# Attention values times output weights in 128-row blocks, six DMAs for one, and an expert load moved forward

## The chip, the cores and the metric

The kernel runs on one core of a Trainium2 chip. The metric is the device time of one execution in microseconds (us). Its engines are TensorE (PE, with PEld for its weight loads), VectorE (DVE), ScalarE (ACT), GpSimd (POOL) and SyncE (SP, which here only issues DMAs). ACT issues DMAs too, on a queue of its own. Each engine runs its instructions in order and waits on semaphores for the others.

## The reference

The program is two transformer layers on x of 4 batches x 512 tokens x 128 features, with a context of 4 x 77 rows of 128 features. All data are fp32.

```python
x = x + xattn(layernorm(x), ctx, ctx)       # 16 heads of 64, relative positions, softmax over 77 keys, Wo, residual, layer norm
x = x + ffn(layernorm(x))                   # quantized SiLU-gated FFN, 512 inner
h = einsum('eth,efh->etf', layernorm(x), ctx); x = x + einsum('etf,efh->eth', gelu(h), ctx)
x = x + moe(layernorm(x))                   # router, top 2 of 8 experts of 256 hidden
```

Inside xattn the part that the change touches is

```python
out = einsum('bijn,bjdn->bidn', attn, hv)   # probabilities times values, per head n
out = (out * hw).reshape(B, L, 64 * 16) @ Wo + residual
```

which the kernel computes as probabilities times (values times the head's part of Wo). The rows j of (values times Wo) are 77 for each batch and head, 128 features wide.

In the FFN, an activation row is scaled with `scale = 127 / clip(max|x|, 1e-5)`, rounded, and scaled back.

## The kernel before, in words

The 2048 tokens are 16 tiles of 128 (t), in 4 groups of 4 (g = batch). One hand-written list of steps, ORDER (L69), gives every engine the order of its work: each engine walks the list and emits its own part of each step, if it has one, with the semaphore waits that the part needs. So a step's place in the list is its place in the queue of each engine that it uses. The steps, by their names in the list:

- hk, ka, hv: projections of the context to keys and values, each in two halves, copied out of PSUM by ACT (first half) and DVE (second half). hv and hk use full 128 rows of the weights, ka 64 rows a head.
- vo (L998, eight steps): values times Wo. Each step fills two PSUM banks; each bank holds 77 rows (one batch) times 4 heads times 128 features, four fp32 products of 64 rows contraction (two instructions each). The banks are copied to `vo`, in SBUF, by ACT and DVE (L289).
- vw (L518): ACT issues one DMA that writes `vo` to `scratch` in HBM. vi (L346): SP waits for it (`vo_out`) and reads back a batch's values as rows of (head, key), b = 0 and 1 early, b = 2 and 3 when pv has freed a buffer.
- ha, hb, bd (64 units), rd: queries times the position table. A bd unit is copied by ACT and DVE to one of nine band buffers, SP writes it out (L362), and rd (L366) reads it back skewed. A band buffer is used again only when its write has landed.
- c (L1079): scores of a tile, three pieces; DVE adds the positions (L813). mx, ex, nm: softmax, where mx and nm are DVE reductions followed by wide POOL instructions (L450, L454) and ex is ACT's exponential. pt, pu (L1106): transposes; pv (L1121): probabilities times values, 20 instructions.
- ya to yn, fs to fd: residual, layer norm, quantized FFN by groups (fi, L848: scales of a group) and tiles (fg, L859: gated product and its scale).
- gs, gx, gn, gh, go, rs, rx, rn, rh, rl, rw, rb: cross product with the context (gh has the gelu, L662; go, L1181, is the product after it) and the router.
- sp (two steps): the first expert weights `ew1` are split in a high part (ACT, L652) and a low part (POOL, L473). m (L1218): 16 first products a group, of three instructions; n (L1237): 8 second products a group with `ew2`. m0.0 is the first m step.

SP walks its part of the list and then runs what is written behind it: the small late loads, `ew2` after all scores (`c_done`, because it lies over the keys), then `ew1`, then the stores of the output. ACT's sp (L651) waits for `in_experts`, which both expert loads feed.

```python
sp.wait_ge(c_done, 3 * T)
load(ew2, "ew2", in_experts)

sp.wait_ge(bd_done, UNITS)
load(ew1, "ew1", in_experts)
```

Of the kernel before, what the change touches and what calls it, by code (L numbers as in the profile page):

```python
# [82 lines left out]
def build(nc, d, out):  # L83
    ctx = ExitStack()
    with ctx:
# [61 lines left out]
        def view(a, n):  # L147
# [12 lines left out]
        vo = view(RW[0:J, :], D)  # L160
# [58 lines left out]
        in_r, in_a, in_wq, in_ctx, in_wv, in_wk, in_wo, in_ffn, in_small, in_first, in_const, in_mask, in_late, in_experts = (  # L219
            sem(f"in_{n}") for n in ("r", "a", "wq", "ctx", "wv", "wk", "wo", "ffn", "small", "first", "const", "mask", "late", "experts"))  # L220
# [105 lines left out]
        with nc.Block() as block:  # L326
            @block.sync
            def _(sp):
# [55 lines left out]

                load(ctxT2, "ctxT", in_late)
# [16 lines left out]
            def _(pool):  # L402
# [88 lines left out]
            def _(act):  # L491
# [220 lines left out]
            def _(dve):  # L712
# [135 lines left out]
                def fi_step(g):  # L848
# [3 lines left out]
                    link(nc.vector.tensor_scalar(am[:, s], am[:, s], 1e-5, None, ALU.max))  # L852
                    link(nc.vector.reciprocal(inv[:, s], am[:, s]))
                    nc.vector.tensor_scalar(inv[:, s], inv[:, s], 127.0, None, ALU.mult).then_inc(xi_done, 1)
                    for k in range(2):
                        last = nc.vector.tensor_scalar(dq[:, k, s], am[:, s], wmean[:, k:k + 1], 1.0 / 127.0, ALU.mult, ALU.mult)
                    last.then_inc(dq_done, 1)

                def fg_step(t):  # L859
# [6 lines left out]
                    link(nc.vector.tensor_scalar(hm[:, one], hm[:, one], 1e-5, None, ALU.max))  # L866
                    link(nc.vector.reciprocal(hinv[:, one], hm[:, one]))
                    nc.vector.tensor_scalar(hinv[:, one], hinv[:, one], 127.0, None, ALU.mult).then_inc(hs_done, 1)
                    nc.vector.tensor_scalar(hdq[:, one], hm[:, one], wmean[:, 2:3], 1.0 / 127.0, ALU.mult, ALU.mult)
# [83 lines left out]
            def _(pe):  # L953
# [44 lines left out]
                def vo_step(n):  # L998
# [317 lines left out]
```

## Time and profile before

| | |
|---|---|
| median of 3 runs | 383.34 us (382.96 to 384.02) |
| profiled execution, its own time | 383.52 us |
| its span, first to last instruction | 381.6 us |
| mean granted clock of TensorE in it | 0.989 |
| busy: PE, DVE, ACT, POOL | 359.5, 246.7, 246.6, 139.1 us |

Busy time is the union of an engine's instructions; matmuls overlap in it, so a busy PE need not be at its peak. A granted clock of 1.00 is TensorE's upper level (2.4 GHz), 0.50 the lower (1.2 GHz).

### The profile page before, as it was taken

The numbers are of one execution on the slowest core, as the hardware profiler recorded it, in microseconds if no ns is written. First come the engines' busy times: TensorE is split into PE (matmuls) and PEld (weight loads), VectorE is DVE, ScalarE is ACT, GpSimd is POOL, SyncE is SP. The second block draws the span as 40 slices with busy tenths as digits, with TensorE's granted clock in tenths as the row PEclk, the third lists the DMA queues.
The fourth block names the chain that finished last, engine by engine and source line by source line (L and its number), as shares of the span: only waits on it lengthen the run. The fifth ranks groups of instructions, "written<-read, shape, count | busy, mean of one in ns | idle before, by whom it ended". The sixth has DMA issues, their size and how long they took to land.

```text
span 381.6 us, 10534 instructions
## 1 busy us (share of the span) xinstructions
PE 359.5 (94%) x4033; PEld 267.7 (70%) x4042; DVE 246.7 (65%) x740; ACT 246.6 (65%) x513; POOL 139.1 (36%) x138
## 2 busy tenths in 40 slices
PE   8899999999999999999977599899999999999996
PEld 7554456845557684687554479787888888898795
DVE  1754444458688787888899386859765865454244
ACT  1457665553367775777874788789987895565630
POOL 0550000004276788654666586625321120021000
PEclk9999999999999999999999699999999999999999
DMA  8953579779997566289605000000000000000000
GB/s 267 367 168 122 184 169 178 183 191 255 240 287 185 139 161 138 76 195 199 142 0 202 20 1 3 0 2 1 2 30 0 2 1 2 27 3 2 28 0 29
DMA packets 58229, 40.06 MB, mean 105 GB/s; under 512 B 36693, under 2 KB 55517, under 8 KB 57924
## 3 DMA queue, kind: packets, MB, share of 16 engines
q1 hardware_dynamic: 51480, 34.79, 34.9%
q10 hardware_dynamic: 6699, 4.60, 4.1%
q8 instruction: 33, 0.54, 0.7%
q14 instruction: 17, 0.13, 0.1%
HBM read 21.65 MB, written 17.73 MB: 103 GB/s over the span
## 4 chain that ended last, share of the span: by engine, by line
PE 82%; DVE 6%; ACT 5%; DMA 3%; issue 2%; DVEq 0%; SPq 0%; ACTq 0%
PE ps L1250 14%; PE ps L1052 9%; PE ps L1090 8%; PE ps L1128 8%; PE ps L1036 4%; PE ps L1030 4%; PE ps L1233 4%; PE ps L1112 4%; PE ps L1235 3%; PE ps L1234 3%; PE ps L1006 3%; PE ps L995 3%; PE ps L1092 2%; DMA RP<-in_ew 2%; PE ps L1154 2%
## 5 line engine op out<-in xcount | busy, mean ns | idle before, releaser
L450 POOL TENSOR_TENSOR RS<-RS,mx 128x1232 f32<-128x1232 f32 x16 | 35.9, 2249 | 80.2 <-DVE mx L819 80.2
L1250 PEld LDWEIGHTS ps<-RE,RP 128*128 128x128 f32 x512 | 60.6, 192 | 3.3 <-issue 1.6
L1250 PE MATMUL ps<-RE,RP 128*128 128x128 f32 x512 | 61.8, 275 | 0.1
L701 ACT ACTIVATE RP<-ps,RL 128x512 f32<-128x512 f32 x64 | 43.7, 685 | 20.6 <-PE ps L1235 20.1
L940 DVE SCALAR_TENSOR_TENSOR x<-ps,RL,x 128x128 f32<-128x128 f32 x128 | 36.0, 343 | 29.7 <-PE ps L1250 28.1
L1090 PE MATMUL ps<-keysA,qT 128*128 128x512 f32 (+1 forms) x96 | 43.2, 531 | 1.4 <-DVE RS L813 1.4
L454 POOL TENSOR_TENSOR RS<-RS,fac 128x1232 f32<-128x1232 f32 x16 | 36.0, 2249 | 18.0 <-DVE fac L829 17.4
L1128 PE MATMUL ps<-outV,RT 128*128 128x128 f32 (+1 forms) x320 | 38.8, 276 | 0.9 <-DVE x L873 0.9
L1128 PEld LDWEIGHTS ps<-outV,RT 128*128 128x128 f32 (+1 forms) x320 | 37.2, 192 | 3.0 <-issue 1.8
L1052 PEld LDWEIGHTS ps<-RP 64*32 64x32 f32 x2048 | 24.5, 106 | 19.4 <-issue 17.5
L1052 PE MATMUL ps<-RP 64*32 64x108 f32 x2048 | 37.2, 259 | 0.4 <-issue 0.2
L813 DVE TENSOR_TENSOR RS<-ps,RS 128x512 f32<-128x512 f32 (+1 forms) x48 | 26.6, 581 | 13.9 <-PE ps L1092 13.6
L1233 PE MATMUL ps<-tsplit,ew_hi 128*128 128x512 f32 x64 | 31.0, 484 | 0.4 <-ACT RP L701 0.3
L414 POOL TENSOR_SCALAR negm<-mv 128x4 f32<-128x4 f32 x16 | 3.9, 243 | 74.8 <-DVE mv L730 74.6
L1090 PEld LDWEIGHTS ps<-keysA,qT 128*128 128x128 f32 x96 | 16.0, 189 | 19.1 <-DVE RS L813 9.8
L548 ACT COPY RP<-ps 128x216 f32<-128x216 f32 x64 | 21.8, 340 | 11.7 <-PE ps L1052 11.1
L1112 PE MATMUL ps<-ident,RS 128*128 128x128 f32 (+1 forms) x160 | 24.1, 283 | 2.0 <-ACT RT L571 1.2
L1235 PE MATMUL ps<-tsplit,ew_lo 128*128 128x512 f32 x64 | 25.2, 394 | 0.0
L1234 PE MATMUL ps<-tsplit,ew_hi 128*128 128x512 f32 x64 | 25.1, 393 | 0.0
L1112 PEld LDWEIGHTS ps<-ident,RS 128*128 128x128 f32 (+1 forms) x160 | 18.7, 143 | 7.5 <-issue 5.3
L824 DVE TENSOR_REDUCE sm<-RS 128x16 f32<-128x1232 f32 x16 | 22.8, 1425 | 0.1
L819 DVE TENSOR_REDUCE mx<-RS 128x16 f32<-128x1232 f32 x16 | 22.6, 1430 | 0.2
(152 smaller groups left out, 687.9 us busy)
## 6 DMA issues: line engine op xcount, KB each, us to landing
skew_scratch<-RP SPq DMA_DIRECT2D x64, 216.0 KB, 3.8
RS<-skew_scratch SPq DMA_DIRECT2D x64, 154.0 KB, 4.3
vo_scratch<-RW ACTq DMA_DIRECT2D x1, 2464.0 KB
outV<-vo_scratch SPq DMA_DIRECT2D x4, 576.0 KB, 4.9
x<-in_x SPq DMA_DIRECT2D x4, 256.0 KB, 9.5
RE<-in_ew SPq DMA_DIRECT2D x1, 1024.0 KB, 4.8
RP<-in_ew SPq DMA_DIRECT2D x1, 1024.0 KB, 6.9
out<-x SPq DMA_DIRECT2D x4, 256.0 KB, 2.1
```

The source lines that it names most:

```text
L450: nc.gpsimd.tensor_tensor(s_heads(t), s_heads(t), wide(mx, t), ALU.subtract).then_inc(sm_sub, 1)
L454: nc.gpsimd.tensor_tensor(s_heads(t), s_heads(t), wide(fac, t), ALU.mult).then_inc(sm_norm, 1)
L701: nc.scalar.activation(ehT[:, k, :], ps[:, e1_bank(g, k), :], ACT.Silu, bias=eb1[:, k:k + 1]).then_inc(eh_done, 1)
L940: last = nc.vector.scalar_tensor_tensor(x[:, t, :], ps[:, e2_bank(g, e), D * k:D * k + D], weights(g)[:, k, e:e + 1], x[:, t, :], ALU.mult ...
L1052: last = nc.tensor.matmul(ps[ROWS * h:ROWS * h + ROWS, band_bank(u, side), WIN * i:WIN * i + WIN], hqr[half, (pair + i) % HQR, P * m + ROW ...
L1090: nc.tensor.matmul(ps[:, 4 + k % 2, 0:n], qT[:, t, :], keysG[:, t // GT, s:s + n], start=True, stop=False)
L1112: last = nc.tensor.transpose(ps[0:KROWS[kk], 4 + j % 2, P * m:P * m + P], s_tile(t)[:, P * kk:P * kk + KROWS[kk]], ident[:, :])
L1128: last = nc.tensor.matmul(ps[:, 7, 0:D], pT[0:KROWS[kk], t % 2, kk, :], values[0:KROWS[kk], kk, t // GT % VR, :], start=(kk == 0), stop=(k ...
L1233: nc.tensor.matmul(ps[:, e1_bank(g, k), :], hi, t_hi, start=True, stop=False)
L1234: nc.tensor.matmul(ps[:, e1_bank(g, k), :], hi, t_lo, start=False, stop=False)
L1235: nc.tensor.matmul(ps[:, e1_bank(g, k), :], lo, t_hi, start=False, stop=True).then_inc(e1_done, 1)
L1250: last = nc.tensor.matmul(ps[:, e2_bank(g, e), D * k:D * k + D], ehT[:, 2 * e + i, P * k:P * k + P], ew2[:, 2 * e + i, :], start=(i == 0), ...
```

## The change: blocks of 128 rows, six transfers, an earlier load

The rows of (values times Wo) are computed over the 308 rows of all batches together, in chunks of 128, 128 and 52, instead of four times 77. That makes six vo steps of the eight. `vo` in SBUF now has the chunk as its second dimension. One DMA to `scratch` becomes six, one for each overlap of a chunk with a batch (77, 51, 26, 77, 25 and 52 rows); vi waits for all of them. `ew1` is loaded behind SP's part of the list, ahead of the small late loads, and has a semaphore apart from `ew2`'s. In fi and fg the clamp and the division by 127 become one instruction, so that the multiplication by 127 goes; the following products lose their factor. ORDER is written anew.

```diff
+VCH = -(-BJ // P)
+VROWS = [min(P, BJ - P * c) for c in range(VCH)]
+VO_PARTS = [(b, c, max(J * b, P * c), min(J * b + J, P * c + P)) for b in range(B) for c in range(VCH)
+            if max(J * b, P * c) < min(J * b + J, P * c + P)]
...
-        vo = view(RW[0:J, :], D)
+        vo = view(RW[:, 0:VCH * NH * D], NH * D).rearrange("p c (n m) -> p c n m", m=D)
...
-                b, k = divmod(j, 4)
-                return copy(vo[:, b * NH:b * NH + NH, :][:, same_half(k), :], view(bank[0:J, :], D))
+                c, k = divmod(j, 4)
+                rows = slice(0, VROWS[c])
+                return copy(vo[rows, c, same_half(k), :], view(bank[rows, :], D))
...
-                        sp.wait_ge(vo_out, 16)
+                        sp.wait_ge(vo_out, 16 * len(VO_PARTS))
...
+                sp.wait_ge(bd_done, UNITS)
+                load(ew1, "ew1", in_ew1)
                 load(ctxT2, "ctxT", in_late)
                 load(ctxJ[0:J], "ctxJ", in_late)
...
                 sp.wait_ge(c_done, 3 * T)
-                load(ew2, "ew2", in_experts)
-
-                sp.wait_ge(bd_done, UNITS)
-                load(ew1, "ew1", in_experts)
+                load(ew2, "ew2", in_ew2)
...
                     pool.wait_ge(sp_hi, i + 1)
+                    pool.wait_ge(c_done, 3 * T)
...
-                def vw_step(_):
-
-                    act.wait_ge(two_act, all_of("vo"))
-                    act.wait_ge(two_dve, all_of("vo"))
-                    act.dma_start(scratch.rearrange("b n j m -> j (b n) m"), vo).then_inc(vo_out, 16)
+                def vw_step(k):
+
+                    b, c, lo, hi = VO_PARTS[k]
+                    copied = max(two["vo", 2 * c], two["vo", 2 * c + 1]) + 1
+                    act.wait_ge(two_act, copied)
+                    act.wait_ge(two_dve, copied)
+                    act.dma_start(scratch[b, :, lo - J * b:hi - J * b, :].rearrange("n j m -> j n m"), vo[lo - P * c:hi - P * c, c, :, :]).then_inc(vo_out, 16)
...
-                    act.wait_ge(in_experts, 16 * 2)
+                    act.wait_ge(in_ew1, 16)
...
-                    link(nc.vector.tensor_scalar(am[:, s], am[:, s], 1e-5, None, ALU.max))
-                    link(nc.vector.reciprocal(inv[:, s], am[:, s]))
-                    nc.vector.tensor_scalar(inv[:, s], inv[:, s], 127.0, None, ALU.mult).then_inc(xi_done, 1)
+                    link(nc.vector.tensor_scalar(am[:, s], am[:, s], 1e-5, 1.0 / 127.0, ALU.max, ALU.mult))
+                    nc.vector.reciprocal(inv[:, s], am[:, s]).then_inc(xi_done, 1)
...
-                        b, k = divmod(2 * n + i, 4)
+                        c, k = divmod(2 * n + i, 4)
                         for m, h in enumerate(range(NH)[same_half(k)]):
-                            last = nc.tensor.matmul(ps[0:J, turn_bank("vo", n, i), D * m:D * m + D], hvT[halfrows(h), h // 2, J * b:J * b + J],
+                            last = nc.tensor.matmul(ps[0:VROWS[c], turn_bank("vo", n, i), D * m:D * m + D], hvT[halfrows(h), h // 2, P * c:P * c + VROWS[c]],
                                                     wo[halfrows(h), h // 2, :], start=True, stop=True)
...
                     pe.wait_ge(eh_done, g * ECH + 2 * e + 2)
+                    if (g, e) == (0, 0):
+                        pe.wait_ge(in_ew2, 16)
```

The fg step's scale changes as fi's does. The list before, around vo and vw, and from c14 to m0.0:

```
vo0 ws0 hb7 ha7 vo1 rd2 bd24 vo2 bd25 rd3 vo3 bd26 vo4 bd27 vo5 bd28 vo6 bd29 vo7 bd30 bd31 qw0 rd4 ha8 vw0 hb8 ha9 bd32 hb9 bd33 c0 mx0 rd5 bd34 bd35 rd6 c1 vi0 vi1 mx1 ha10 ex0 c2 bd36 c3
...
c14 mx14 gx0 c15 fq1 mx15 nm11 ex14 nm12 gn0 sp0 ex15 gh0 pv10 pt11 go0 rs0 nm13 xb2 pu11 fg4 pt12 rx0 pu12 pv11 vi3 fg5 rn0 pt13 nm14 pv12 fh4 ya2 m0.0
```

and after:

```
vo0 bd23 ms0 vo1 bd24 vw0 vo2 bd25 vo3 bd26 vo4 vo5 vw1 rd3 qw0 hb7 bd27 ha7 vw2 hb8 bd28 ha8 bd29 c0 bd30 bd31 mx0 c1 vw3 mx1 rd4 ha9 ex0 c2 vw4 nm0 bd32 bd33 ex1 rd5 hb9 c3 vw5 bd34 rd6 vi0 vi1 c4
...
c14 fd3 rd15 gs0 fs1 pu9 ex13 pt10 pv9 mx14 pu10 gx0 fn1 nm11 ex14 c15 sp0 fi1 pt11 gn0 mx15 pu11 nm12 fx1 pv10 ex15 nm13 gh0 pv11 vi3 pt12 go0 rs0 pu12 nm14 pt13 pu13 nm15 fq1 pv12 rx0 fg4 rn0 pt14 fh4 ya2 pv13 xb2 fg5 pu14 rh0 yx2 m0.0
```

## Rows read from the trace of the kernel before

**Rows 1.** Busy time by stage: stretch, then length, busy us (instructions), granted clock.

```profile
57.00:79.00 22.00, 21.76 (x431) 16.44 (x429) 9.29 (x15) 11.17 (x26) 0.00 (x0) 1.00 0.77 169
...
161.00:200.40 39.40, 35.34 (x301) 26.33 (x295) 34.83 (x92) 31.19 (x68) 22.54 (x22) 1.00 0.66 136
200.40:227.30 26.90, 19.61 (x123) 15.80 (x123) 18.54 (x41) 18.46 (x37) 18.94 (x14) 0.87 0.21 79
227.30:280.20 52.90, 50.18 (x366) 42.59 (x368) 40.20 (x162) 45.12 (x91) 25.93 (x34) 1.00 0.00 1
280.20:377.80 97.60, 97.30 (x684) 85.39 (x684) 52.25 (x229) 60.59 (x100) 11.90 (x20) 1.00 0.03 9
```

**Rows 2.** Timeline of 188 to 232: start, length, engine, instruction, [idle before and releaser].

```profile
204.13 0.43 SPq L330 DMA_DIRECT2D RP<-in_ew  x1
...
211.04 1.04 ACT L652 CAST ew_hi<-RP 128x1024 fp32r<-128x1024 f32 x1 [4.60 <-DMA RP<-in_ew]
...
212.62 2.34 POOL L473 TENSOR_TENSOR ew_lo<-RP,ew_hi 128x1024 fp32r<-128x1024 f32 x1
...
215.17 2.08 PE L1185 MATMUL ps<-RL 77*128 77x128 f32 x8 [3.72 <-ACT RL L662]
...
217.04 0.64 PE L1112 MATMUL ps<-ident,RS 128*128 128x128 f32 x2
...
220.81 0.41 PE L1112 MATMUL ps<-ident,RS 128*128 128x128 f32 x2 [0.88 <-ACT RT L571]
```

**Rows 3.** Busy time in two stretches around that (PE, PEld, DVE, ACT, POOL, clock).

```profile
190.00:204.00 14.00, 11.36 (x62) 6.96 (x61) 13.17 (x28) 8.98 (x21) 8.52 (x8) 1.00 0.00 0
...
215.20:219.40 4.20, 3.98 (x17) 3.64 (x19) 1.97 (x10) 2.88 (x6) 0.00 (x0) 0.50 0.00 0
```

**Rows 4.** The chain that ended last: start, us, what.

```profile
27.80 0.53 PE ps L1052 x32
...
29.39 0.72 PE ps L1017 x4
...
57.80 1.23 PE ps L995 x4
...
75.70 1.53 PE ps L1006 x16
...
221.23 2.23 PE ps L1128 x20
...
300.47 0.89 PE ps L1185 x8
```

**Rows 5.** Instruction groups by form: busy us, mean ns, idle before.

```profile
L289 DVE COPY RW<-ps 77x512 f32<-77x512 f32 x8 | 5.5, 687 | 10.4 <-PE ps L1006 10.4
```

**Rows 6.** Timeline: vw's DMA, c3, vi0, the next band write, pv0, vi3.

```profile
80.17 0.32 ACTq L522 DMA_DIRECT2D vo_scratch<-RW  x1
...
94.89 1.13 PE L1090 MATMUL ps<-keysA,qT 128*128 128x512 f32 x2
...
101.01 0.39 SPq L354 DMA_DIRECT2D outV<-vo_scratch  x1
...
105.80 3.52 SPq L362 DMA_DIRECT2D skew_scratch<-RP  x6
...
119.31 1.94 PE L1128 MATMUL ps<-outV,RT 128*128 128x128 f32 x15
...
181.70 1.87 SPq L355 DMA_DIRECT2D outV<-vo_scratch  x1
```

**Rows 7.** The page's DMA issues: count, KB each, median us to landing.

```profile
skew_scratch<-RP SPq DMA_DIRECT2D x64, 216.0 KB, 3.8
...
RP<-in_ew SPq DMA_DIRECT2D x1, 1024.0 KB, 6.9
```

**Rows 8.** Timeline of DVE and POOL, 192 to 200.

```profile
195.07 1.91 DVE L854 TENSOR_SCALAR inv<-inv 128x4 f32<-128x4 f32 x1
...
192.50 4.46 POOL L450 TENSOR_TENSOR RS<-RS,mx 128x1232 f32<-128x1232 f32 x2 [1.73 <-DVE mx L819]
```

More of the change, by code:

```diff
@@ new lines @@
+hk0 qs1 hb0 ha0 hb1 bd0 bd1 hk1 ha1 hk2 wt0 bd2 bd3 hk3 bd4 bd5 ha2 hb2 qn1 qs2 bd6 bd7 hb3 ws0 ka0 bd8 bd9 ka1 ha3 bd10 ka2 bd11 bd12 ka3 bd13 ka4 bd14 ka5 bd15 ka6 ha4 ka7 hb4 qs3 rd0 hv0 bd16 ha5 bd17 hb5 rd1 qn2 bd18 bd19 hv1 bd20 hv2 hv3 ha6 rd2 bd21 hb6 qn3 bd22 vo0 bd23 ms0 vo1 bd24 vw0 vo2 bd25 vo3 bd26 vo4 vo5 vw1 rd3 qw0 hb7 bd27 ha7 vw2 hb8 bd28 ha8 bd29 c0 bd30 bd31 mx0 c1 vw3 mx1 rd4 ha9 ex0 c2 vw4 nm0 bd32 bd33 ex1 rd5 hb9 c3 vw5 bd34 rd6 vi0 vi1 c4 mx2 bd35 pt0 hb10 bd36 ex2 bd37 nm1 ha10 bd38 c5 bd39 mx3 pu0 bd40 ha11 bd41 nm2 pt1 ex3 bd42 bd43 c6 hb11 rd7 mx4 mx5 pu1 ha12 nm3 hb12 bd44 bd45 pv0 bd46 pt2 pv1 pu2 bd47 mx6 ex4 rd8 pt3 rd9 pv2 bd48 bd49 hb13 nm4 bd50 ex5 xb0 c7 bd51 pu3 rd10 ha13 ex6 mx7 nm5 nm6 pt4 ex7 pv3 pu4 bd52 bd53 ha14 ya0 c8 hb14 nm7 rd11 bd54 yx0 bd55 c9 yn0 mx8 hb15 mx9 pt5 bd56 pu5 bd57 c10 fs0 bd58 mx10 ex8 bd59 ha15 ex9 pv4 pt6 nm8 bd60 fn0 bd61 c11 fi0 bd62 nm9 pu6 bd63 fx0 pv5 ex10 rd12 pt7 nm10 fq0 pv6 pu7 mx11 fg0 pt8 pv7 vi2 fg1 fh0 pu8 ya1 rd13 ft0 xb1 fg2 fh1 pv8 fh2 yx1 c12 ft1 mx12 fd0 fg3 pt9 ft2 fh3 yn1 fd1 ex11 c13 fd2 ft3 rd14 ex12 mx13 c14 fd3 rd15 gs0 fs1 pu9 ex13 pt10 pv9 mx14 pu10 gx0 fn1 nm11 ex14 c15 sp0 fi1 pt11 gn0 mx15 pu11 nm12 fx1 pv10 ex15 nm13 gh0 pv11 vi3 pt12 go0 rs0 pu12 nm14 pt13 pu13 nm15 fq1 pv12 rx0 fg4 rn0 pt14 fh4 ya2 pv13 xb2 fg5 pu14 rh0 yx2 m0.0 rl0 ft4 pv14 fh5 m0.1 pt15 yn2 rw0 fs2 m0.2 fd4 fg6 pu15 rb0 fn2 m0.3 n0.0 fh6 ft5 fi2 fg7 m0.4 fx2 pv15 ya3 ft6 m0.5 n0.1 sp1 fd5 fq2 m0.6 fg8 fh7 m0.7 ft7 fd6 fh8 xb3 m0.8 fd7 yx3 gs1 n0.2 m0.9 fg9 yn3 ft8 m0.10 n0.3 gx1 fs3 m0.11 fg10 fd8 gn1 fh9 m0.12 gh1 fh10 n0.4 m0.13 go1 rs1 ft9 n0.5 fg11 ft10 m0.14 n0.6 rx1 m0.15 fh11 fd9 rn1 fd10 n0.7 fn3 rh1 fi3 m1.0 m1.1 ft11 m1.2 fx3 m1.3 rl1 m1.4 fd11 fq3 m1.5 m1.6 rw1 gs2 fg12 m1.7 m1.8 rb1 gx2 n1.0 m1.9 n1.1 fh12 gn2 fg13 m1.10 gh2 m1.11 n1.2 go2 m1.12 ft12 fh13 rs2 fg14 m1.13 n1.3 m1.14 ft13 fd12 rx2 n1.4 fg15 m1.15 rn2 n1.5 rh2 fh14 fd13 m2.0 rl2 m2.1 ft14 n1.6 fh15 m2.2 fd14 ft15 m2.3 m2.4 rw2 fd15 gs3 m2.5 m2.6 rb2 m2.7 gx3 n1.7 m2.8 n2.0 m2.9 m2.10 gn3 m2.11 m2.12 gh3 n2.1 m2.13 go3 m2.14 rs3 rx3 n2.2 n2.3 n2.4 n2.5 rn3 n2.6 m2.15 rh3 m3.0 m3.1 rl3 m3.2 m3.3 n2.7 m3.4 m3.5 m3.6 m3.7 rw3 m3.8 m3.9 rb3 m3.10 m3.11 n3.0 m3.12 n3.1 m3.13 m3.14 n3.2 m3.15 n3.3 n3.4 n3.5 n3.6 n3.7
@@ L218, in build @@
         in_x = [sem(f"in_x{g}") for g in range(GROUPS)]
-        in_r, in_a, in_wq, in_ctx, in_wv, in_wk, in_wo, in_ffn, in_small, in_first, in_const, in_mask, in_late, in_experts = (
-            sem(f"in_{n}") for n in ("r", "a", "wq", "ctx", "wv", "wk", "wo", "ffn", "small", "first", "const", "mask", "late", "experts"))
+        in_r, in_a, in_wq, in_ctx, in_wv, in_wk, in_wo, in_ffn, in_small, in_first, in_const, in_mask, in_late, in_ew1, in_ew2 = (
+            sem(f"in_{n}") for n in ("r", "a", "wq", "ctx", "wv", "wk", "wo", "ffn", "small", "first", "const", "mask", "late", "ew1", "ew2"))
         pe_job, act_job, dve_job = sem("pe_job"), sem("act_job"), sem("dve_job")
@@ L599, in gx_step @@
                     if g == 0:
-                        act.wait_ge(vo_out, 16)
+                        act.wait_ge(vo_out, 16 * len(VO_PARTS))
                     else:
@@ L851, in fi_step @@
                     link(nc.vector.tensor_reduce(out=am[:, s], in_=xf, axis=AX.X, op=ALU.max, apply_absolute_value=True))
-                    link(nc.vector.tensor_scalar(am[:, s], am[:, s], 1e-5, None, ALU.max))
-                    link(nc.vector.reciprocal(inv[:, s], am[:, s]))
-                    nc.vector.tensor_scalar(inv[:, s], inv[:, s], 127.0, None, ALU.mult).then_inc(xi_done, 1)
+                    link(nc.vector.tensor_scalar(am[:, s], am[:, s], 1e-5, 1.0 / 127.0, ALU.max, ALU.mult))
+                    nc.vector.reciprocal(inv[:, s], am[:, s]).then_inc(xi_done, 1)
                     for k in range(2):
-                        last = nc.vector.tensor_scalar(dq[:, k, s], am[:, s], wmean[:, k:k + 1], 1.0 / 127.0, ALU.mult, ALU.mult)
+                        last = nc.vector.tensor_scalar(dq[:, k, s], am[:, s], wmean[:, k:k + 1], None, ALU.mult)
                     last.then_inc(dq_done, 1)
@@ L865, in fg_step @@
                     link(nc.vector.tensor_reduce(out=hm[:, one], in_=h, axis=AX.X, op=ALU.max, apply_absolute_value=True))
[L866 to L869, printed above, removed]
+                    link(nc.vector.tensor_scalar(hm[:, one], hm[:, one], 1e-5, 1.0 / 127.0, ALU.max, ALU.mult))
+                    nc.vector.reciprocal(hinv[:, one], hm[:, one]).then_inc(hs_done, 1)
+                    nc.vector.tensor_scalar(hdq[:, one], hm[:, one], wmean[:, 2:3], None, ALU.mult)
                 def fd_step(t):
```

1 line of the change is left out of this document (removed).

## The prediction

> **What bounds the kernel now.** I read the span cut at the first multiplications of the steps that matter, and then the order of events inside the one poor stretch. By stage TensorE (PE) is busy 21.76 of 22.00 us in the stretch of the vo steps and 97.30 of 97.60 from the second group of experts (m1.0) to its last multiplication, but 35.34 of 39.40 between c11 and c15, 19.61 of 26.90 between c15 and the first expert multiplication, m0.0, and 50.18 of 52.90 from there to m1.0 [rows 1]. So two things can shorten the run: PE work taken out of a full stage, and PE idleness taken out of 161 to 280 us. From m1.0 on both orders hold the same PE steps (one, fd10, is taken ahead of it), so what is gained before m1.0 should come through whole, and nothing is gained behind it.
>
> In the poor stretch, look at PE's longest wait. It starts go0 at 215.17 after 3.72 us without work, waiting for ScalarE's gelu (L662), so it was free at 211.45. ScalarE (ACT) came to the gelu late because it had stood 4.60 us in sp0 (L652), until 211.04, for the first expert weights, ew1. SyncE (SP) issued that load only at 204.13, behind a wait for the last score multiplication [rows 2]. The granted clock was 0.50 from 215.2 to 219.4 [rows 3]: it fell in the gap. Ahead of it, from 190 to 204, VectorE (DVE) is the full engine, 13.17 of 14.00 us, and PE has 11.36 [rows 3].
>
> **The change, part by part.**
>
> *Fewer vo steps.* Eight steps of 16 instructions become six. In its full stage a vo step takes 1.53 us of PE and is followed at once by the next step [rows 4]: 2 x 1.53 = 3.06 us. The output grows from 77 to 128 rows (52 in the last chunk), while the moving operand keeps its 128 columns. Is a wider product dearer? No row shows it. Products with all 128 rows and columns of the stationary operand run 20 in 2.23 us, 0.11 each against 1.53/16 = 0.096 here [rows 4]; at that price six steps cost 96 x 0.11 = 10.6 us against 12.24, a gain of 1.6. But vo uses half of the rows, each half by turns, and the ka step, which does so with 128 columns, runs 4 instructions of 308 columns in 0.72 us where the same with full rows (hv) takes 1.23 [rows 4]. The halves overlap at that width too, so I take 3.06; bounds 1.6 and 3.06. Two copies out of PSUM go from ACT and two from DVE, 0.69 us each on DVE [rows 5]; both engines are about half idle there (9.29 and 11.17 of 22.00 [rows 1]): nothing; without that cover 1.4.
>
> *Six DMAs for one.* Each costs ACT an issue, 0.32 us for the one seen [rows 6]; five more are 1.6 us, less the two copies, on the half idle ACT: nothing; without cover about 0.4. vw0 waits for DVE's copy of vo1, with a band unit between, so ACT is hardly held, and behind it stand only ACT's next copies. Who waits for all six is vi0 on SP; that is a rival below.
>
> *ew1 earlier.* The load moves on SP past nine small loads, the wait for the scores and ew2's load, to just behind vi3, which SP ended at 181.70 + 1.87 = 183.57. The load took 6.9 us to land [rows 6, 7], so it is there near 190.5, some 16 us ahead of sp0, which ACT reached at 211.04 - 4.60 = 206.44 [rows 2]. The nine small loads land behind it, well ahead of gh0, which PE reached about when ACT reached sp0. ew2 keeps its place behind the scores; from 204.1 and 6.9 us it lands by 211, and n0.0, which now waits for it, comes behind m0.0 at 227.3 [rows 1, 2]: 16 us of cover, nothing. POOL's new wait in sp0 is for scores that are done by then: nothing. With the load out of the way ACT is up to 4.60 us earlier, and what is late next is PE itself, in pt11 until 211.45. So I take the 3.72 of PE; bounds 0 (another wait takes its place) and 4.60.
>
> *The clock.* Without the gap, no fall. go0 took 2.08 us at half clock and 0.89 in a later group; pu11's two products took 0.64, pu12's, once the clock was back, 0.41 [rows 2, 4]. 1.19 + 0.23 = 1.42 us; what was slow behind these I leave out, because PE stood 0.88 us for ACT ahead of pu12, which hides it. Bounds 0 and 1.42.
>
> *DVE's shorter scale computation.* One small instruction goes from each of 4 fi and 16 fg steps, most of them in stages where PE is full. But fi1's (L854), in the stretch where DVE is full, took 1.91 us and ended at 196.98, when POOL's wide subtraction (192.50 + 4.46 = 196.96) ended [rows 8]: it seems to have stood for that. It is gone, and fi1 stands behind c15 in the new order. Bounds 0 (a neighbour is caught instead) and 1.91; I take 0.9, the middle. The Trainium skill (SBUF — State Buffer, Who interferes with whom) says that a tensor_scalar in its two-port mode and a GpSimd instruction exclude each other for the whole of the one that began first; the trace agrees at this place (1.91 us, the same end), and since by that rule the tensor_scalar that stays (the clamp) can be caught as well, the sum would be 0.9 smaller by it.
>
> *The new order.* Ahead of c15 PE has the same steps as before less vo6 and vo7. Between c15 and m0.0 it gets five more, pt14, pv13, rh0, pu13 and pu14, some 4 us, of which pv13 alone is 2.23 [rows 4]. They fill idleness ahead of m0.0 and shorten m0.0 to m1.0 by as much; this is how a saved wait can be kept while m0.0's own chain runs. Against it, POOL's part of sp0 (2.34 us [rows 2]) now stands ahead of mx15, and so ahead of the gelu. I set 0 for both together; bounds 2.3 dearer and 14.00 - 11.36 = 2.6 cheaper, the idleness ahead of c15 [rows 3].
>
> **Sum.** 3.06 + 3.72 + 1.42 + 0.9 = 9.1 us. The profiled execution took 383.52 us, of which 381.6 is the span and 1.9 lies around it; it stands 0.18 above the median of 383.34. 383.5 - 9.1 = **374.4 us**.
>
> **The rivals.**
>
> *The load's part is given back.* ACT was only the last to be late; mx15 behind sp0 on POOL, or DVE, could hold the gelu as long. For it: DVE's 13.17 of 14.00 and POOL's 2.34. Against it: DVE loses work, and five PE steps are put into the gap. Only the vo steps remain, 383.5 - 3.06 = 380.4, or a little more, 378 to 381. Chance 0.15.
>
> *More than the sum.* The upper bounds together, 3.06 + 4.60 + 1.42 + 1.91 + up to 2.6 = 11.0 to 13.6, so 369.9 to 372.5; under 371 with chance 0.08.
>
> *No change.* The wider product is dearer (1.6 only), and a new wait ahead of the gelu stays as long as the old one and a little longer: within 1.2 us (0.3%, about what a measurement of this kernel tells from no change). Chance 0.05.
>
> *Slower: the last of the six DMAs holds SP.* vi0 and vi1 now wait for all six, and vw5 is issued by ACT behind c3. While SP stands there, bands from 35 on are not written out, and the ring of nine stops the copy of bd44. Before, pv0 began 119.31 - 94.89 = 24.4 us behind c3 [rows 6]. The new order puts ha10 and bd34 to bd36 more between, takes bd46 out, and has bd44 and bd45 ahead of pv0; with 0.53 us for a band unit [rows 4] and about 1.0 for ha10 (its 1024 columns at the rate of hv's 1232 in 1.23) that is 24.4 + 1.0 + 1.6 - 0.5 - 1.1, some 25 us from c3 to bd44. SP was 105.80 - 101.01 = 4.8 us with vi0 and vi1, and a band takes 3.8 to land [rows 6, 7]. So PE is stopped if vw5 lands more than 25 - 8.6 = 16.4 us behind c3's start; from there each us costs one, and from 16.4 + 9.1 = 25.5 on the kernel is slower: at 29 us it would be 383.5 + 3.5 = 387. For it: the one DMA of 2464 KB left at 80.5 and was there only by 101.0, when vi0 was issued: 20.5 us, behind some 3.5 us of c3 itself 24. Against it: vw5 holds 52 of 308 rows, 20.5 x 52/308 = 3.5 us at that rate, and the rest is spread ahead. Chance 0.10. The Trainium skill (DMA: Bandwidth & Descriptors, Bandwidth) has the rule to batch transfers to 1 MiB or more, which speaks against six of 0.2 to 0.6 MB; with the 2.0 us that it gives each as a fixed cost (Anatomy of one DMA), five more would be 10 us in all, an estimate from that page, and no row so far shows such a piece.
>
> **How the numbers follow.** The forecast, 371 to 378 us, has 0.62: its low end is the upper bounds (3.06 + 4.60 + 1.42 + 1.91 = 11.0) and some of the order's 2.6, its high end the vo steps with half of the load's wait and half of the clock's (3.06 + 1.86 + 0.7 = 5.6). With 0.15 for the load given back and 0.08 for more, faster by over 0.3% has 0.85; no change 0.05; slower 0.10. The range that should hold 8 in 10 goes from 370.3 to 380.8: it takes in the given-back case and leaves out slower, most of no change, and the far end of more.
>
> **What would show it.** Right: L1006 with 96 instead of 128 instructions, in steps of 1.53 us; the ew1 load issued near 180, and L652 with no wait for a DMA; go0 0.89 us in all four groups, and the granted clock at 1.00 up to the last multiplication; no small DVE instruction near 1.9 us before c15; c15 to m0.0 near 24 us, m0.0 to m1.0 near 49, m1.0 to the last multiplication as before, 97.6. Wrong: a PE wait of over 2 us near bd44 or in front of go0, a fall of the clock elsewhere, or vo steps of 1.77 us (16 x 0.11).

## The result, and the profile after

The changed kernel takes 376.99 us (median; 376.13 to 377.16) against 383.34, a ratio of 0.983 with a 95% interval of 0.9811 to 0.9848: 1.7% faster. The forecast was 374.4, so 2.6 us of the 9.1 that it added up did not come. The profiled execution took 377.16 us, with a span of 375.1. Every ratio in this document is against executions of the kernel before that were timed beside the run (medians of 383.3 to 383.7 us), and the last experiment's leaves out one execution of six in the slow state.

The stages of the changed kernel, cut at the same first multiplications as before, then the stretch with the half clock. Columns: stretch, length, busy us of PE, PEld, DVE, ACT and POOL, granted clock, DMA share, GB/s.

```profile
57.00:71.50 14.50, 13.79 (x264) 11.34 (x263) 5.96 (x10) 6.91 (x16) 0.00 (x0) 1.00 0.77 188
160.10:195.70 35.60, 34.02 (x289) 25.55 (x287) 30.25 (x83) 28.70 (x62) 20.75 (x18) 1.00 0.89 174
195.70:224.30 28.60, 23.81 (x158) 19.16 (x157) 23.80 (x53) 23.73 (x51) 23.81 (x18) 0.94 0.11 38
224.30:273.60 49.30, 46.50 (x336) 38.61 (x339) 36.99 (x142) 42.10 (x83) 22.70 (x33) 1.00 0.01 1
273.60:371.30 97.70, 97.23 (x678) 84.99 (x680) 51.97 (x228) 61.12 (x104) 11.95 (x20) 1.00 0.02 9
203.00:206.70 3.70, 3.70 (x21) 3.68 (x19) 3.63 (x7) 3.40 (x11) 3.46 (x2) 0.54 0.62 259
```

Against [rows 1] the three stages between c11 and m1.0 together take 113.5 us instead of 119.2. That is 5.7 less, where the load, the clock and the scale were to bring 3.72 + 1.42 + 0.9 = 6.04. From m1.0 on nothing changed. The shortfall lies ahead of c11, which came only 0.9 us earlier (160.1 instead of 161.0) where the vo steps alone were to bring 3.06. Executions differ by up to 1 us ahead of c0: in the traces of the load alone and of the scale alone, whose steps up to c0 are those of the kernel before, c0 came at 83.1 and 83.7 instead of 84.1, and c11 at 160.1 and 160.6.

The load itself did what was forecast. It is issued at 184.38, ACT starts sp0 with no wait for it, and go0 follows with no wait and at full clock, 1.06 instead of 2.08 us [rows 2]. From the timeline of the changed kernel:

```profile
184.38 0.43 SPq L335 DMA_DIRECT2D RP<-in_ew  x1
...
202.12 1.04 ACT L659 CAST ew_hi<-RP 128x1024 fp32r<-128x1024 f32 x1
...
212.01 1.06 PE L1190 MATMUL ps<-RL 77*128 77x128 f32 x8
```

One of the four long vo steps and the start of the last two in the chain of the changed kernel (start, us, what), then the last two and the step behind them in its timeline:

```profile
58.50 1.64 PE ps L1011 x16
...
67.72 1.02 PE ps L1011 x11
```

```profile
67.64 1.56 PE L1011 MATMUL ps<-RT,RS 64*52 64x128 f32 x16
69.48 1.57 PE L1011 MATMUL ps<-RT,RS 64*52 64x128 f32 x16 [0.28 <-ACT RW L294]
71.29 0.35 PE L1029 MATMUL ps<-outV,RT 128*128 128x3 f32 x2 [0.23 <-ACT RW L294]
```

Four steps of 128 rows take 1.64 us, more than the 1.53 of before [rows 4]. The last two have no band unit between them and wait for ACT's copies; with the wait of the step behind them they hold PE from 67.72 to 71.29, 3.57 us. In all 4 x 1.64 + 3.57 = 10.13 us, so the steps gave 12.24 - 10.13 = 2.1.

A band lands in 3.0 us where it took 3.8, the load in 7.1 where it took 6.9 [rows 7]. The first tensor_scalar of fi1, now behind c15, runs uncaught [rows 8]. From the page and the timeline:

```profile
skew_scratch<-RP SPq DMA_DIRECT2D x64, 216.0 KB, 3.0
...
RP<-in_ew SPq DMA_DIRECT2D x1, 1024.0 KB, 7.1
```

```profile
202.63 0.17 DVE L859 TENSOR_SCALAR am<-am 128x4 f32<-128x4 f32 x1
```

Two more waits of PE, and ACT's third DMA issue, in the timeline of the changed kernel:

```profile
74.29 3.17 ACTq L529 DMA_DIRECT2D vo_scratch<-RW  x1
...
77.57 0.69 ACT L549 ACTIVATE RP<-ps,vbc 128x512 f32<-128x512 f32 x1 [2.65 <-PE ps L1057]
...
108.05 0.39 PE L1057 MATMUL ps<-RP 64*32 64x108 f32 x7 [1.61 <-issue]
...
200.85 0.65 PE L1095 MATMUL ps<-keysA,qT 128*128 128x224 f32 x2 [2.83 <-DVE RS L820]
...
202.58 1.44 PE L1117 MATMUL ps<-ident,RS 128*128 128x128 f32 x8 [0.98 <-POOL RS L458]
```

The 1.61 us are inside one band unit, after 25 of its 32 instructions, where the kernel waits for nothing. The waits of 2.83 and 0.98 stand in c15 and ahead of pt11, and behind them the granted clock fell to its lower level: 0.54 on average from 203.0 to 206.7. ACT's issue of 3.17 us is new too. The 2.65 us that stand at ACT's next copy are no second wait: they run from 74.92 to 77.57 and contain most of the issue, which ended at 77.46. The other five issues took 0.26 to 0.32.

### The profile page after: what moved, and what is told of

The parts are those of the page before. It is cut to its first block, busy times and chain, and to the rows that moved or that the text cites. A ratio compares the mean times of both kernels' runs of the same rounds, so it can differ in the third digit from the quotient of the medians.

```text
span 375.1 us, 10453 instructions
## 1 busy us (share of the span) xinstructions
PE 356.3 (95%) x4000; PEld 265.2 (71%) x4010; DVE 242.2 (65%) x718; ACT 244.5 (65%) x511; POOL 139.4 (37%) x138
## 4 chain that ended last, share of the span: by engine, by line
PE 84%; DVE 8%; ACT 3%; issue 2%; POOL 1%; DVEq 0%; ACTq 0%; POOLq 0%
PE ps L1257 15%; PE ps L1057 9%; PE ps L1095 8%; PE ps L1133 7%; PE ps L1035 4%; PE ps L1041 4%; PE ps L1238 4%; PE ps L1117 4%; PE ps L1240 3%; PE ps L1239 3%; PE ps L1000 3%; PE ps L1011 2%; PE ps L1097 2%; PE ps L1159 2%; PE ps L1022 2%
## 5 line engine op out<-in xcount | busy, mean ns | idle before, releaser
L454 POOL TENSOR_TENSOR RS<-RS,mx 128x1232 f32<-128x1232 f32 x16 | 35.9, 2250 | 59.6 <-DVE mx L826 59.6
L458 POOL TENSOR_TENSOR RS<-RS,fac 128x1232 f32<-128x1232 f32 x16 | 36.0, 2251 | 13.3 <-DVE fac L836 12.5
L1133 PEld LDWEIGHTS ps<-outV,RT 128*128 128x128 f32 (+1 forms) x320 | 38.1, 195 | 1.7 <-issue 1.3
```

What stands on the lines that cost most here:

```text
L454: nc.gpsimd.tensor_tensor(s_heads(t), s_heads(t), wide(mx, t), ALU.subtract).then_inc(sm_sub, 1)
L458: nc.gpsimd.tensor_tensor(s_heads(t), s_heads(t), wide(fac, t), ALU.mult).then_inc(sm_norm, 1)
L1133: last = nc.tensor.matmul(ps[:, 7, 0:D], pT[0:KROWS[kk], t % 2, kk, :], values[0:KROWS[kk], kk, t // GT % VR, :], start=(kk == 0), stop=(k ...
```

## The experiments

**The load alone** (old order, old vo, old scale).

```diff
+                sp.wait_ge(bd_done, UNITS)
+                load(ew1, "ew1", in_ew1)
                 load(ctxT2, "ctxT", in_late)
...
-                load(ew2, "ew2", in_experts)
-                sp.wait_ge(bd_done, UNITS)
-                load(ew1, "ew1", in_experts)
+                load(ew2, "ew2", in_ew2)
```

> The kernel before with the ew1 load alone moved forward (its own semaphore; old order, old vo, old scale). Theory A (the prediction's terms add): PE's wait of 3.72 us ahead of go0 and the half clock behind it (1.42) both go, so 5.1 us faster, about 378.2. Rival B (the load's part is given back): POOL's subtraction of sp0 or DVE holds the gelu as long, under 1 us faster. Between: the wait goes but the clock still falls in a gap elsewhere, about 2 to 3.7 us faster.

Measured: 379.38 us against 383.45, ratio 0.9897 (0.987 to 0.9924), 4.0 us faster (2.9 to 5.0); its span is 376.6 instead of 381.6. The line of sp0 has no wait and go0 no gap in this run's timeline, and from c15 to m0.0 it takes 22.50 us instead of 26.90 [rows 1] (stretch, as above):

```profile
205.79 1.07 ACT L652 CAST ew_hi<-RP 128x1024 fp32r<-128x1024 f32 x1
...
210.76 1.06 PE L1185 MATMUL ps<-RL 77*128 77x128 f32 x8
...
215.17 0.41 PE L1112 MATMUL ps<-ident,RS 128*128 128x128 f32 x2 [1.83 <-ACT RT L571]
```

```profile
199.90:222.40 22.50, 17.84 (x124) 13.89 (x123) 19.22 (x41) 18.79 (x37) 18.92 (x14) 1.00 0.13 48
```

The granted clock did not fall between c15 and m0.0. Theory A is right in mechanism and about 1 us too large: the wait and the slow clock both went, but the stretch became 4.4 us shorter and not 5.1, and a new wait of 1.83 us stands behind go0. The other 0.5 us of the span stands ahead of c15 (199.9 instead of 200.4), where this run is the kernel before. "Given back" is refuted.

**The six vo steps and six DMAs alone, all six issued in a row.**

```diff
-... vo5 bd28 vo6 bd29 vo7 bd30 bd31 qw0 rd4 ha8 vw0 hb8 ...
+... vo5 bd28 bd29 bd30 bd31 qw0 rd4 ha8 vw0 vw1 vw2 vw3 vw4 vw5 hb8 ...
```

> The kernel before with the six vo steps and six DMAs alone (all six issues where the one stood; the last two vo steps apart by a band unit, as the old order has it). Theory A (steps of 1.53 us as before): 3.06 us faster, 380.3. Theory A' (the step of 1.64 us seen in the changed kernel): 12.24 less 4 x 1.64 less 2 x 1.06 = 3.6 at most where the short steps are not held, so 2.6 to 3.6 faster. Rival (the last DMA holds SP, and the ring of nine bands stops bd44): a PE wait of over 2 us near bd44 and less than 1 us gained, or slower.

Measured: 399.0 us, ratio 1.0404 (1.0374 to 1.0433): 15.5 us slower. The place is neither SP nor bd44. ACT stood in its six issues, and PE for ACT, in this run's timeline:

```profile
77.00 17.32 ACTq L529 DMA_DIRECT2D vo_scratch<-RW  x6
94.42 0.69 ACT L549 ACTIVATE RP<-ps,vbc 128x512 f32<-128x512 f32 x1 [16.80 <-issue]
...
95.21 0.97 PE L1059 MATMUL ps<-RP 64*32 64x108 f32 x32 [16.34 <-issue]
```

The first issue took 0.32 us, as the single one of 2464 KB had [rows 6], but the third took 9.38. ACT copies band units, so an engine in the middle of the chain was held by its own DMA queue. None of the three theories named this place; the rival's "slower" came true for another reason.

**The shorter scale computation alone** (the diff of fi_step and fg_step, nothing else).

> The kernel before with the shorter scale computation of fi and fg alone. Theory A (the prediction's middle): 0.9 us faster, 382.4. Rival (the clamp that stays is caught behind POOL's subtraction in its place): no difference, within 0.4. Upper bound: 1.9 faster.

Measured: 382.66 us, ratio 0.9993 (0.9969 to 1.0016): no difference that can be told. Why shows in this run's timeline of DVE and POOL, where before L854 stood for 1.91 us [rows 8]:

```profile
194.47 2.17 DVE L855 TENSOR_SCALAR dq<-am,wmean 128x4 f32<-128x4 f32 x2
...
192.03 4.46 POOL L450 TENSOR_TENSOR RS<-RS,mx 128x1232 f32<-128x1232 f32 x2 [1.72 <-DVE mx L819]
```

POOL's subtraction ends at 196.49 and DVE's next pair, which took 0.35 us before, ends at 196.64. The instruction that was caught is gone, and the next tensor_scalar is caught in its place. It is the dq product, not the clamp that the prediction named.

**All three edits, old order, six DMAs in a row.**

> All three edits of the code together in the order of the kernel before (without its vo6 and vo7, the six DMAs where the one stood). Theory A (the terms add and the new order brings nothing): 9.1 us faster, 374.2. Theory C (the new order cost time, in c15's wait for DVE, the clock and POOL's chain to m0.0): clearly faster than the changed kernel's 377.0. Theory D (the new order brings what the old cannot): slower than 377.0.

Measured: 395.02 us, ratio 1.0305 (1.0278 to 1.0332), 11.7 us slower. The parts add within a microsecond: 15.5 - 4.0 - 0.3 = 11.2, by their ratios. The issues in a row decide it, so this run says nothing on the order itself.

**The six vo steps with the DMAs spread over the old order.**

```diff
+... vo2 vw0 bd25 ... bd27 vw1 vo5 bd28 bd29 vw2 bd30 ... ha8 vw3 hb8 ha9 bd32 hb9 vw4 bd33 c0 mx0 vw5 ...
```

> The kernel before with the six vo steps alone again, but the six DMAs spread over some 20 us of the old order, as the change spreads them. Theory S (the 15.5 us lost with six issues in a row were ScalarE's, held in them): the PE stall of 16.5 us is gone, and the kernel is 2 to 3.6 us faster than before. Rival T (the six pieces themselves are slow, wherever they are issued, and hold whatever waits for them): still slower than before, by over 5 us.

Measured: 388.69 us, ratio 1.0119 (1.0087 to 1.0151), 4.6 us slower (3.3 to 5.8). So spreading cured two thirds. The third issue still held ACT, and PE behind it:

```profile
73.56 8.73 ACTq L529 DMA_DIRECT2D vo_scratch<-RW  x1
...
83.94 2.05 PE L1037 MATMUL ps<-qT,RM 128*128 128x512 f32 x2 [6.87 <-ACT RP L541]
```

The DMA rows of 66.0 to 71.1 (the piece of 77 rows) and then of 71.2 to 82.2 (the piece of 51 rows, until ACT came free), q10 being ACT's queue; packets, MB, share of 16 DMA engines:

```profile
q10 hardware_dynamic: 1243, 0.63, 44.1%
```

```profile
q1 hardware_dynamic: 2334, 1.40, 48.0%
q10 hardware_dynamic: 632, 0.32, 11.6%
```

The first piece left whole in 5 us, about 240 packets per us; of the second 632 packets left in 11 us, 57 per us. Both are counted from the issue, with some 2 us ahead of the first packets. So it is not the spacing alone: one piece is slow. Theory S falls; of theory T the mechanism fits, a piece that is slow and holds what waits for it, though of one piece and not of all six.

**All three edits, old order, DMAs spread in the same way.**

> All three edits of the code, old order, the six DMAs spread as in the run before this one. By adding up: load 4.0, scale 0.3, vo 2 to 3.6, so 375.5 to 377.2. Theory C (the new order cost what the prediction is short of): 374.4 or less, clearly below the changed kernel's 377.0. Theory D (the terms were too large and the new order costs nothing): 376 to 377.5.

Measured: 383.89 us, ratio 1.0 (0.9977 to 1.0023). PE stood 6.4 us for ACT at the same place, behind a third issue of 8.31. The expectation had not counted that; neither theory can be read from this run.

**The spread run with two pieces cut.**

```diff
-VO_PARTS = [(b, c, max(J * b, P * c), min(J * b + J, P * c + P)) for b in range(B) for c in range(VCH)
-            if max(J * b, P * c) < min(J * b + J, P * c + P)]
+VO_PARTS = [(0, 0, 0, 77), (1, 0, 77, 125), (1, 0, 125, 128), (1, 1, 128, 154),
+            (2, 1, 154, 231), (3, 1, 231, 247), (3, 1, 247, 256), (3, 2, 256, 308)]
```

> As the spread run in the old order, but two of its pieces are cut: the 51 rows into 48 and 3, the 25 rows into 16 and 9; eight DMAs at the same six places. In the spread run the piece of 77 rows (1232 packets) left in some 5 us, while the one of 51 rows (816 packets) took some 11 us at about 75 packets per us, and ScalarE's third issue stood 8.73 us behind it. Theory K (a piece of 51 rows is carried by few DMA engines, and the next issue waits for it): the cut piece leaves in about 3 us, the hold and PE's wait of 6.9 us go, and the kernel is 2 to 3 us faster than before instead of 4.6 slower. Rival N (the queue takes only two issues at a time, whatever their rows): with eight issues the hold is at least as long, and the kernel as slow as the spread run or slower. By the Trainium skill (DMA: Bandwidth & Descriptors, Why a DMA increments its semaphore by 16 and not by 1) a transfer is carried by the largest number up to 16 that divides its slowest dimension: 11 DMA engines for 77 rows, 3 for 51, 5 for 25, 16 for 48, which is theory K.

Measured: 381.44 us, ratio 0.9947 (0.9923 to 0.9972): 2.0 us faster than before (1.1 to 3.0), and 6.6 faster than the spread run. Theory K holds; the rival, a limit on the count of issues, does not. In this run's ACT timeline the third issue is one of 0.36, the fourth of 0.35; the DMA rows are those of 72.3 to 76.3, the stretch of the cut piece (a later pair of issues took 1.98 us together and held nothing):

```profile
72.73 0.36 ACTq L529 DMA_DIRECT2D vo_scratch<-RW  x1
74.70 0.35 ACTq L529 DMA_DIRECT2D vo_scratch<-RW  x1
```

```profile
q10 hardware_dynamic: 616, 0.31, 32.5%
```

That is 154 packets per us instead of 57, again counted from the issue. The Trainium skill (DMA: Bandwidth & Descriptors, Why a DMA increments its semaphore by 16 and not by 1) has a transfer carried by the largest number up to 16 that divides its slowest dimension. The traces agree, by the packets that ACT's queue moved beyond the data. Added up over the pieces, the engines by that rule are 11 in the kernel before, 11 + 3 + 13 + 11 + 5 + 13 = 56 with six pieces and 11 + 16 + 3 + 13 + 11 + 16 + 9 + 13 = 92 with eight: 45 more, and then 36 more. The data are the same, and the queue's packets on the pages of the kernel before, the spread run and this run grow by just these numbers, as one packet for each engine of each piece would have it:

```profile
q10 hardware_dynamic: 6699, 4.60, 4.1%
q10 hardware_dynamic: 6744, 4.60, 4.1%
q10 hardware_dynamic: 6780, 4.60, 4.2%
```

The first piece of the spread run has 77 x 16 = 1232 packets of data among its 1243, which is 11 more. The vo steps here are undisturbed in the chain, four of 1.64 us and two of 1.49:

```profile
67.94 1.64 PE ps L1013 x16
70.11 1.49 PE ps L1013 x16
```

That makes 9.54, a gain of 2.7, and c0 starts at 81.5 instead of 83.1 to 84.1 (the traces of the kernel before, the load alone and the scale alone).

**The changed kernel with the load late again** (the same lines as in the first diff, moved back behind ew2's load).

> The changed kernel with the ew1 load back behind the scores and ew2's load. Theory A (the load is worth the same in the new order): 4 to 6 us slower than the changed kernel, 381 to 383, with PE standing some 4 us ahead of go0. Rival B (in the new order something else, DVE or POOL, sets m0.0): under 1 us slower.

Measured: 384.1 us, ratio 1.0008 (0.9985 to 1.0031): as slow as before, 7 us behind the changed kernel. ACT's and PE's waits in this run's timeline:

```profile
210.11 1.04 ACT L660 CAST ew_hi<-RP 128x1024 fp32r<-128x1024 f32 x1 [6.69 <-DMA RP<-in_ew]
...
211.78 0.66 PE L1118 MATMUL ps<-ident,RS 128*128 128x128 f32 x2 [5.75 <-ACT RT L579]
```

Rival B falls, and theory A was too low: the wait is 5.75 us, in pu11 and not ahead of go0, and the clock was at its lower level from 201 to 214.5. The new order reaches sp0 earlier (ACT stood from 203.4 on, 206.4 before) and puts pt11's copies right behind it, so the same late load costs 7 us in it and about 4 in the old one. Without the load the rest of the change brings nothing.

**nm11 ahead of c15 on VectorE, in the changed kernel.**

```diff
-... gs0 fs1 pu9 ex13 pt10 pv9 mx14 pu10 gx0 fn1 nm11 ex14 c15 ...
+... gs0 fs1 nm11 pu9 ex13 pt10 pv9 mx14 pu10 gx0 fn1 ex14 c15 ...
```

> The changed kernel with one step moved: nm11 (the sums and factors of tile 11's softmax) ahead of pv9 and mx14 on VectorE, so that c15's additions no longer stand behind it. Theory E (c15's wait of 2.83 us for VectorE, the one of 0.98 ahead of pt11 and the clock that falls behind them cost the time): the wait falls to about 1.2, the clock stays, and the kernel is 2 to 4 us faster than the changed one, 373 to 375. Rival F (GpSimd's chain of softmax products to the first expert multiplication sets the end of the stretch, and PE's waits ahead of it are only slack): under 0.7 us faster.

Measured: 377.6 us, ratio 0.9838 (0.9797 to 0.988): the same as the changed kernel, to within some 2 us. c15's wait fell from 2.83 to 1.14 us as expected, and pt11's second half took it over, in this run's timeline:

```profile
199.28 0.65 PE L1095 MATMUL ps<-keysA,qT 128*128 128x224 f32 x2 [1.14 <-DVE RS L820]
...
203.45 0.93 PE L1117 MATMUL ps<-ident,RS 128*128 128x128 f32 x4 [2.85 <-ACT hw L564]
```

The first expert multiplication came at 224.7 (224.3 in the changed kernel). Theory E falls: the wait at c15 was slack. The chain of this run comes to pt11 through POOL's products (L458, L454, until 202.07) and ACT. That the clock falls behind the waits is seen in both runs, for 3.4 us each; what it costs could not be separated, but in both the chain runs through PE from pt11 to go0, so what PE loses there stands in it.

**Two steps moved behind the first expert multiplication** (in the changed kernel).

```diff
-... nm14 pt13 pu13 nm15 fq1 pv12 rx0 fg4 rn0 pt14 ... m0.0 rl0 ft4 ...
+... nm14 pt13 pu13 fq1 pv12 rx0 rn0 fg4 pt14 ... m0.0 nm15 rl0 ft4 ...
```

> The changed kernel with two steps moved in the stretch from c15 to m0.0: nm15 behind m0.0 on GpSimd (2.31 us of it), and fg4 behind rn0. Theory F (GpSimd's chain, softmax products and the last addition of the router, and ScalarE's table load ahead of the split of the tokens set m0.0): m0.0 comes 1.1 to 2.1 us earlier, and the kernel is 0.5 to 2 us faster than the changed one. Rival (the waits come back in the first expert group, where nm15 and fg4 are wanted): under 0.4 us.

Measured: 381.1 us, ratio 0.9934 (0.9905 to 0.9963), 4 us slower than the changed kernel. From c15 to m0.0 it takes 30.4 us instead of 28.6 and from there to m1.0 52.9 instead of 49.3. The half clock came earlier and stayed longer, and new waits stand in the first group (a stretch, and two lines of the timeline):

```profile
200.00:206.70 6.70, 6.56 (x33) 6.54 (x34) 5.27 (x9) 5.53 (x13) 5.88 (x4) 0.54 0.45 157
```

```profile
225.78 1.06 PE L1206 MATMUL ps<-RL 128*128 128x8 f32 x8 [0.87 <-ACT RL L686]
...
229.00 2.47 PE L1133 MATMUL ps<-outV,RT 128*128 128x128 f32 x20 [1.67 <-DVE RL L901]
```

The rival's waits came back, and cost far more than its 0.4 us; which of the two steps did it stays open. One thing of this run counts for the forecast. Its steps up to c15 are those of the changed kernel, yet c11 came at 157.7, 2.4 us earlier, 0.4 of it ahead of c0. The band unit that had the wait of 1.61 us ran through:

```profile
105.39 0.60 PE L1057 MATMUL ps<-RP 64*32 64x108 f32 x32
105.92 1.09 PE L1117 MATMUL ps<-ident,RS 128*128 128x128 f32 x8
```

**A version meant to be better**: the changed kernel with the two pieces cut, the two moved steps, and a band unit between the last two vo steps.

> The changed kernel with three things: the pieces of 51 and 25 rows cut as in the run before the last, a band unit between the last two vo steps (their two waits of about 0.7 us for ScalarE's copy go), and the two steps moved as in the run before this one. Theory: 1.4 us by the vo steps, 0.5 to 2 by the two moved steps, nothing by the cut, since ScalarE's hold of 3.17 us is hidden here: 373.5 to 375. Rival (what is gained ahead of c11 is given back before it, as the first 1.1 us were): 375 to 377.

Measured: 380.27 us, ratio 0.9911 (0.9879 to 0.9943). That is slower than theory and rival had it. It carries the loss of the moved steps, with 52.9 us from m0.0 to m1.0 once more. The band unit brought nothing, because it was taken from between the two vo steps ahead, which then stood side by side and waited for ACT's copy instead; c0 came at 77.4 (77.1 in the changed kernel). The cut pieces ended the hold, as no issue took over 0.54 us, and c0 shows no gain from that: in this order the hold was hidden.

**All three edits, old order, DMAs spread and cut.**

> All three edits of the code in the old order, the DMAs spread as before and the pieces of 51 and 25 rows cut: what is left of the change when its own order is taken out and its slow pieces too. By the stages of the runs so far: the first score multiplication at 81.5 as in the cut run, then the lengths of the run with all three edits in the old order (about 116.1 to c15, 22.5 to m0.0, 52.8 to m1.0, 97.4 to the last multiplication), so the last one starts at 370.3 instead of 371.1 in the changed kernel. Theory D (the terms add, and the new order is worth nothing beyond the room it gives to the slow pieces): 375.5 to 376.8, the changed kernel or a little better. Rival (the new order is worth something of its own): 378 or more.

Measured: 376.9 us, ratio 0.9807 (0.9783 to 0.9831), where the changed kernel has 0.983 (0.9811 to 0.9848): the same time within what can be told. Theory D holds: the new order is worth nothing of its own that these intervals show (they leave room for a loss of some 2 us or a gain of 0.3) beyond hiding ACT's hold. The last multiplication started at 372.3, not 370.3, because c15 to m0.0 took 24.4 us instead of the 22.5 of the uncut run with all three edits, at a mean clock of 0.86:

```profile
197.80:222.20 24.40, 20.51 (x124) 16.89 (x124) 18.38 (x39) 18.47 (x36) 19.00 (x14) 0.86 0.13 44
```

No version was clearly better than the changed kernel.

## Why the prediction was right, and where it was not

*The load and the clock behind it* (3.72 + 1.42): right in mechanism, about 1 us too large. Alone they brought 4.0 us of time, and 4.4 between c15 and m0.0. Part of that is in the clock's term, which set 2.08 us for go0 in the timeline against 0.89 in the chain; in the timeline go0 takes 1.06 at the upper level, so the term is 1.02 + 0.23 = 1.25. In the new order the load is worth 7, because that order would wait longer for it. What the prediction did not see is that the clock would fall at another place: 3.4 us at the lower level behind the waits at c15. pt11, gn0, pu11 and pv10 there took 1.44, 1.06, 0.63 and 3.12 us instead of 1.04, 0.60, 0.41 and 2.40 at the upper one, 1.8 in all.

*The vo steps* (3.06): here the sum failed. The step was mis-sized, and part of it was lost again.
- The price of 1.53 us a step does not hold for 128 output rows. It is 1.64 there and 1.49 for 52, which makes a gain of 2.7. The prediction took the lowest price of its bounds, from the ka row; the wider product costs 7% more, between that and the highest, 1.77.
- The last two steps, put side by side in the new order, wait for ACT's copies. That leaves 2.1.
- A wait of 1.61 us inside a band unit then takes most of the rest. With 3.06 - 2.1 = 1.0 it makes 2.6 us. By the trace of the kernel before c11 came 2.2 us late, and by the other two traces of the old order 2.6 to 3.1; where the wait is missing, the stretch from c0 to c11 is 81.0 us long instead of 83.0.

*That wait* no term had. Its cause was not tried, only seen. Five traces have the new order at that place. In the changed kernel and two variants that have the wait (1.61, 1.08 and 1.07 us), a block of instructions is fetched between 105 and 107.2 us, and the wait begins within half a us of the end of the fetch. In the two that have none it is fetched between 102 and 104.1, well ahead of that band unit. In these five traces PE has no other wait of over 0.7 us between 30 and 375 us in which nothing is awaited. The DMA rows of the changed kernel, 105 to 106, and of the run with two steps moved, 102 to 103:

```profile
q1 hardware_dynamic: 489, 0.30, 110.9%
q8 instruction: 1, 0.02, 7.2%
```

```profile
q8 instruction: 1, 0.02, 7.0%
```

The DMA engines are full at that time (q1 is SP's queue) with vi0's reads and with a burst of bands that SP had held back (nine from 104.2 on). They are as full in the two runs without the wait, so that alone does not make it. The Trainium skill (Runtime: NRT & Kernel Launch, Instruction fetch mechanics) has a sequencer fetch its program in blocks of 16 KiB over a queue of its own, mostly hidden. The trace agrees with the block's size (0.02 MB), and shows a place where it seems not to have been hidden. Why the fetch comes later in three of the five runs stays open.

*The six DMAs* (nothing): the sum was right for this order and the reason was wrong, so that was luck. "ACT is hardly held" failed: the third issue held it for 3.17 us here, 8.7 in the spread run and 9.4 in a row. In the changed kernel this hold came while PE had other work: the PE unit that ACT was to copy next started at 76.57 and takes 0.6 us, and ACT came free at 77.46, about 0.3 us behind its end. The slower rival looked for the danger on SP. There SP came straight from its band reads to vi0, in the changed kernel's timeline:

```profile
94.09 3.70 SPq L383 DMA_DIRECT2D RS<-skew_scratch  x4
97.90 1.22 SPq L359 DMA_DIRECT2D outV<-vo_scratch  x1
```

The danger was real, on ACT, and at 15.5 us, with all six in a row, larger than the rival's. The prediction's estimate of 10 us for five more DMAs, from the 2.0 us each of the Trainium skill (DMA: Bandwidth & Descriptors, Anatomy of one DMA), a section on DMAs that GpSimd issues, did not show: with eight pieces issued by ACT the kernel was 2.0 us faster than with the one.

*The scale* (0.9): not to be told from nothing; the interval, 0.6 slower to 1.2 faster, still holds the term. The rule of the Trainium skill (SBUF — State Buffer, Who interferes with whom) on a tensor_scalar and a GpSimd instruction, with its 0.9 less, described what happened (2.17 us in place of 1.91), though on another instruction.

*The new order* (0): right, by the last run, but as a net of gains and losses that the prediction did not name one by one, and so with some luck. It moved idleness, as said: 3.8 us less from c11 to c15, 1.7 more from c15 to m0.0 (the forecast of 24 us there missed, with 28.6), 3.6 less from m0.0 to m1.0 (49.3 for 49). Against that stand the wait of the last two vo steps and the one inside the band unit, which the runs in the old order do not have.

## What to carry to other kernels

When one DMA is cut into several, look at the row counts of the pieces and at the engine that issues them: here the piece of 51 rows left at a quarter of the pace of 77, and the engine stood in its next issue, whatever else it had to do. Price a step from rows of the same width, in one and the same view, and look at what stands between two such steps. A load that is late is worth what the order around it waits, so it is moved first and the order made behind it.

## What the runs showed of the hardware that was not expected

- An issue on ACT's queue took 0.26 to 0.37 us when what was issued before had mostly left, up to 2.5 close behind another piece, and 3.2 to 9.4 behind a piece of 51 rows that was still leaving.
- From its issue on, a piece of 51 rows left at 57 packets per us in the spread run, one of 77 rows at 240, and 48 rows with what followed them at 154.
- A PE step stopped for 1.07 to 1.61 us where no semaphore is awaited, in three traces, each time within half a us behind a fetched block of instructions. That the fetch is the cause is not shown.
- The clock fell to its lower level at other places as soon as the waits moved: not at all with the load alone in the old order, for some 3.4 us in the changed kernel, for over 6 where two more steps were moved.
